# Four reorderings in a two-layer decoder kernel: ScalarE's gates, two memsets on another engine, an earlier mask copy, and VectorE's order in the cross attention

## The chip, the cores and the metric

One core of a Trainium2 chip (trn2) runs the whole kernel. The metric is the device time of one execution in microseconds (us). The engines are named as the profile names them: PE is TensorE (PEld its weight loads), DVE is VectorE, ACT is ScalarE, POOL is GpSimd, SP is SyncE, which only issues transfers here.

## The reference, cut to what matters

Eight sequences of 256 tokens and 512 features pass through six sublayers, each followed by a residual sum and a layer norm. A context of 256 tokens by 256 features feeds the two cross attentions.

```python
x = _layernorm(x + _L0_attn_ref(x, ...))     # 16 heads of 128, causal, rotary, gated keys and values
x = _layernorm(x + _L0_xattn_ref(x, ctx))    # 32 heads of 16, rotary on both sides, all 256 context rows
x = _layernorm(x + _L0_ffn_ref(x, ...))      # mixed LoRA experts
x = _layernorm(x + _L1_attn_ref(x, ...))     # 16 heads of 32, causal
x = _layernorm(x + _L1_xattn_ref(x, ctx, mask))   # 16 query heads, 8 key heads of 128
x = _layernorm(x + _L1_ffn_ref(x, ...))      # ternary weights, int8-like activations
```

The first sublayer's gates are `jax.nn.log_sigmoid(x @ Wg.T)`, summed over time. The cross attentions are plain softmax attention. The last sublayer rounds its weights to -1, 0 or 1 by comparing them with a threshold that comes from the mean of their absolute values.

## The kernel before, in words

Each sublayer is a function (`attn0`, `xattn0`, `ffn0`, `attn1`, `xattn1`, `ffn1`) with a block of its own: every engine has an instruction list written out by Python loops, and the engines meet only through semaphores. Between blocks all engines meet. Products are made of float16 halves (`three`: high by high, high by low, low by high), so nearly every tensor is split: ACT copies the high half, DVE subtracts it from the source to get the low half.

**`attn0`** runs over steps `t`, one head per step, 16 steps per sequence. At step `t` the engines do work of several heads at different lags: scores of head `t`, transposes of the probabilities of head `t-2` (`turn_p`), values of head `t-3` (`pv`). `hi_o` (L713 to L715) is ACT's copy of the output of `pv`; `lo_o` (L799 to L801) is DVE's subtraction after it, and the next `pv` waits for it, because the output bank is single. Once per sequence, at the step with `t = 16b - 10`, ACT also computes the gates of sequence b: Abs, Exp, Ln (L749 to L753). DVE's order in that step ends with `lo_o` and, from the third sequence on (b = 2 to 7), the two layer-norm writes `normal` (L846) of an earlier one. `rowmax` (L779, L780) of the next head comes after them, and `expo` on ACT (L708, L710) waits for `rowmax`.

**`xattn0`** is `small_attention` with tag `c0` and `HB` = 2 (only then do the two big memsets exist; `attn1` has `HB` = 1). Before its loop POOL clears six small tiles (L1139 to L1147) and then two halves of `kS`, each 64 partitions by 8192 float16 elements (L1151, L1152). In the loop's first steps DVE makes low halves of the weights that stream in (`own.low`, L236), rotates the keys and queries (`rotate_parts`, L1485 to L1496), POOL adds the two parts (`add_parts`, L1159), ACT makes the high half (`stack_hi`, L1386), POOL the low half (`stack_lo`, L1166), and PE transposes the result. ACT's list has the weights' high halves (`own.high`, L217) and `stack_hi` in one order.

**`xattn1`** (tag `c1`) handles one sequence `b` after the other. First come 16 projections `i` (4 of keys, 4 of values, 8 of queries); from `i = 12` on, the first two heads' scores are mixed in. Then a loop over `i` from 2 does, per step: on PE `scores(i)`, `turn_p(i-2)`, `pv(i-3)`, `project(i-5)`; on ACT `hi_p(i-2)`, `expo(i)`, `hi_o(i-3)`; on DVE `rowmax(i)` (L2286), `lo_p(i-2)` (L2352), `lo_o(i-3)` (L2357), `invert(i)` (L2294); on POOL the division of the probabilities (L2099), which waits for `invert` and which `turn_p` waits for (L2111). In sequences 1 to 4 DVE also sums absolute weights in some steps (L232), and in the last sequence (b = 7) it turns weights into -1, 0, 1: each step has one piece. The pieces alternate between the kind `sign`, for which ACT first takes sign and absolute value (`feed.high`, L220 and L223, at the end of ACT's step) and DVE needs one instruction (L239), and the kind `signs`, which takes DVE two (L243, L246) and ACT none. `see(b+1)` on POOL copies the mask of the next sequence's context rows (L2091); it waits for

```python
                def see(b):
                    after(pool, s.pr_lo, b, 0)
```

that is, until DVE has finished all 16 projections of the sequence before.

Of the kernel before, what the change touches and what calls it, by code (L numbers as in the profile page):

```python
# [16 lines left out]
P = 128  # L17
B = 8
# [321 lines left out]
def attn0(nc, G, W):  # L340
# [11 lines left out]
    with Scope(nc, "a0", G.low) as sc:  # L352
# [68 lines left out]
        def head(t, lag):  # L421

            return t - lag if 0 <= t - lag < B * H else None
# [38 lines left out]
        with nc.Block() as block:  # L462
# [223 lines left out]
            @block.scalar  # L686
            def _(act):
                def turned(key, out):
                    act.wait_ge(s.t_ready, turn_no[key] + 1)
                    act.copy(out, turn_bank(key)[:, :].rearrange("p (k t) -> p k t", k=HC)).then_inc(s.t_hi, 1)  # L690

                def hi_p(a):
                    b, h = divmod(a, H)
                    T = turn_bank(("p", b, h))
                    act.wait_ge(s.t_ready, turn_no["p", b, h] + 1)
                    if a >= 2:
                        act.wait_ge(s.o_ready, a - 1)
                    for m in range(NT):
                        last = act.mul(pT[0][:, a % 2, m, m * P:N], T[:, m * N + m * P:(m + 1) * N],  # L699
                                       kvh_t[:, b % 2, m, H + h:H + h + 1])  # L700
                    last.then_inc(s.t_hi, 1)

                def expo(a):
                    r, S = a % NPB, bank(("s", *divmod(a, H)))
                    act.wait_ge(s.m_ready, a + 1)
                    if a >= NPB:
                        act.wait_ge(s.t_ready, turn_no[("p", *divmod(a - NPB, H))] + 1)
                    act.activation(prob[:, r, 0, 0:P], S[:, 0:P], ACT.Exp, bias=negmax[:, r, 0:1],  # L708
                                   accum_out=sums[:, r, 0:1])
                    act.activation(prob[:, r, 1, :], S[:, N:2 * N], ACT.Exp, bias=negmax[:, r, 1:2],  # L710
                                   accum_out=sums[:, r, 1:2]).then_inc(s.e_ready, 1)

                def hi_o(a):  # L713
                    act.wait_ge(s.o_ready, a + 1)
                    act.copy(oT[0][:, a % H, :], O[:, 0:N]).then_inc(s.o_hi, 1)  # L715

                def made(key):
                    act.wait_ge(s.x_ready, x_no[key] + 1)
                    return bank(key)

                for t in range(FIRST, LAST):
                    for b, j in due(t, AT_K):
                        c, n = divmod(j, NT)
                        turned(("k", b, j), kT[0][:, c * HC:(c + 1) * HC, n * P:(n + 1) * P])
                    if head(t, 0) is not None:
                        expo(head(t, 0))
                    for b, _ in due(t, (AT_GATES,), 2):
                        act.wait_ge(s.g_sum, b + 1)
                        act.activation(g_fac[:, :], g_cum[:, 0:N], ACT.Exp).then_inc(s.g_exp, 1)
                    if head(t, TURN_P) is not None:  # L730
                        hi_p(head(t, TURN_P))
                    for b, j in due(t, AT_Q, SPLIT_Q):
                        no = 8 * b + j
                        act.wait_ge(s.q_ready, no + 1)
                        act.copy(qT[0][:, 2 * j:2 * j + 2, :], heads2(q_rot[:, no % 2, :])).then_inc(s.q_hi, 1)
                    for b, n in due(t, AT_X):
                        ps = made(("x", b, n))
                        act.copy(xT[0][:, b % 2, :, n * P:(n + 1) * P], ps[:, :].rearrange("p (k t) -> p k t", k=KE))\
                            .then_inc(s.x_hi, 1)
                    for b, _ in due(t, (AT_KV,)):  # L740
                        ps = made(("kv", b, 0))[:, :].rearrange("p (n d) -> p n d", n=NT)
                        act.copy(v[0][:, b % 2, :, :], ps[:, :, D:2 * D]).then_inc(s.v_hi, 1)
                    if head(t, PV) is not None:
                        hi_o(head(t, PV))
                    for b, _ in due(t, (AT_GATES,)):
                        ps = made(("gates", b, 0))
                        if b:
                            act.wait_ge(s.g_sum, b)
                        act.activation(g_abs[:, :], ps[0:2 * H, N:2 * N], ACT.Abs).then_inc(s.g_act, 1)  # L749
                        act.wait_ge(s.g_act, 3 * b + 1)  # L750
                        act.activation(g_abs[:, :], g_abs[:, :], ACT.Exp, scale=-1.0).then_inc(s.g_act, 1)
                        act.wait_ge(s.g_act, 3 * b + 2)
                        act.activation(g_log[:, :], g_abs[:, :], ACT.Ln, bias=1.0).then_inc(s.g_act, 1)  # L753
                    if t in OWN:
                        own.high(act, OWN[t])
                    if t == AT_Q[0] + 3:
                        tables.sines(act)
# [205 lines left out]
def small_attention(nc, G, W, tag, H, D, KVH, causal, from_ctx, bias_dram, at, w, low, fed=None):  # L963
# [19 lines left out]
    with Scope(nc, tag, low) as sc:  # L983
# [124 lines left out]
        with nc.Block() as block:  # L1108
# [29 lines left out]
            def _(pool):  # L1138
# [6 lines left out]
                pool.memset(k_stack[:, :, :, 3, 0:1], SHIFT).then_inc(s.zeroed, 1)  # L1145
                pool.memset(v_ones[0][:, :, :, :, D:VW], 1.0).then_inc(s.zeroed, 1)
                pool.memset(v_ones[1][:, :, :, :, D:VW], 0.0).then_inc(s.zeroed, 1)  # L1147
                if HB > 1:
                    halves = kS[:, :, :, :].rearrange("p c (j e) n -> p c j e n", e=HB)
                    pool.wait_ge(s.zeroed, 6)  # L1150
                    pool.memset(halves[GD:P, :, :, 0, :], 0.0).then_inc(s.zeroed, 1)  # L1151
                    pool.memset(halves[0:GD, :, :, 1, :], 0.0).then_inc(s.zeroed, 1)  # L1152
                    pool.wait_ge(s.zeroed, 8)

                def add_parts(b, kind, n):
                    u = unit(b, kind, n)
# [287 lines left out]
            def _(dve):  # L1444
# [105 lines left out]
                def normalize(b, n):  # L1550
                    dve.wait_ge(s.rstd_ready, NT * b + n + 1)
                    dve.tensor_scalar(G.x[:, b * NT + n, :], G.r[:, n, :], G.mv[:, n, 0:1], G.rstd[:, n:n + 1],
                                      ALU.subtract, ALU.mult).then_inc(s.x_done, 1)

                if not from_ctx:
                    dve.wait_ge(s.zeroed, 8 if HB > 1 else 6)
                for t in range(FIRST, LAST):
# [433 lines left out]
def xattn1(nc, G, W):  # L1991
# [4 lines left out]
    with Scope(nc, "c1", G.low, G.c1_at) as sc:  # L1996
# [72 lines left out]
        with nc.Block() as block:  # L2069
# [15 lines left out]
            @block.gpsimd  # L2085
            def _(pool):
                pool.wait_ge(masks_ready, 1)

                def see(b):
                    after(pool, s.pr_lo, b, 0)  # L2090
                    pool.tensor_copy(seen_now[:, :], seen_col[:, bass.ds(b * NT, NT)]).then_inc(s.seen_ready.handle, 1)  # L2091

                see(0)
                for b in range(B):
                    for h in range(H):
                        if h == 4 and b + 1 < B:
                            see(b + 1)
                        after(pool, s.i_ready, b, h + 1)
                        pool.tensor_tensor(  # L2099
                            prob[:, h % NPB, :, :], prob[:, h % NPB, :, :],  # L2100
                            inv[:, h % NPB, :].rearrange("p (n a) -> p n a", a=1).broadcast_to([P, NT, N]),
                            ALU.mult).then_inc(s.p_ready.handle, 1)
                    for n in range(NT):
                        rstd_on_pool(pool, s, b, n, G)
# [100 lines left out]
            def _(act):  # L2205
# [9 lines left out]
                for b in range(B):  # L2215
                    after(act, s.seen_ready, b, 1)
                    for i in range(NPR):
# [11 lines left out]
                        last.then_inc(s.pr_hi.handle, 1)  # L2229
                        if b == 0 and i % 2:  # L2230
                            feed.high(act, 1)
                        if i == Q0 + 4 or i == Q0 + 6:
                            expo(b, (i - Q0 - 4) // 2)
                    if b == 1:
                        feed.high(act, NSUM)

# [26 lines left out]
            def _(dve):  # L2263
# [26 lines left out]
                def invert(b, h):  # L2290
                    after(dve, s.e_ready, b, h + 1)
                    if h >= NPB:
                        after(dve, s.p_ready, b, h - NPB + 1)
                    dve.reciprocal(inv[:, h % NPB, :], sums[:, h % NPB, :]).then_inc(s.i_ready.handle, 1)  # L2294
# [19 lines left out]
                for b in range(B):  # L2314
                    after(dve, s.seen_ready, b, 1)
                    for i in range(NPR):
# [17 lines left out]
                            measure(b - 1, i)  # L2334
                        elif b and 2 * NT <= i < 3 * NT:
                            normalize(dve, s, b - 1, i - 2 * NT, G)
                        if i == Q0 + 3 or i == Q0 + 5:
                            rowmax(b, (i - Q0 - 3) // 2)
                        if i == Q0 + 5 or i == Q0 + 7:
                            invert(b, (i - Q0 - 5) // 2)  # L2340
                        if b == 0 and i % 2:
                            feed.low(dve, 1)
                        if b == B - 1 and i == 1:
# [16 lines left out]
                    for i in range(2, H + 3):  # L2360
                        if i < H:
                            rowmax(b, i)
                        if i < H + 2:
                            lo_p(i - 2)
                        if 1 <= b <= 4 and 4 <= i < 16 and i % 2:
                            feed.low(dve, 1)
                        if b == B - 1:
                            feed.low(dve, SIGNS[i - 1])
                        if i >= 3:
                            lo_o(i - 3)  # L2370
                        if i < H:
                            invert(b, i)
                    if b == 5:
                        then(dve.memset(total[:, :], 0.0))
                        for i in range(3):
# [614 lines left out]
```

## Time and profile before

| what | value |
|---|---|
| median of three runs | 3103.91 us (3098.8 to 3104.59) |
| the profiled execution, its own time | 3103.91 us |
| its span, first to last instruction | 3102.1 us |
| PE busy | 2771.2 us, 89% |
| DVE busy | 2062.5 us, 66% |
| ACT busy | 1725.8 us, 56% |
| POOL busy | 1543.1 us, 50% |
| mean granted TensorE clock | 0.963 of full speed |

By the timeline `attn0` lasts until about 687 us, `xattn0` from 691.6 (POOL's first memset) to about 1190, `xattn1` from about 2136 to about 2817. The table's shares are means over stages of different kinds; the prediction reads single stretches instead. In the timeline a row has its start, its duration, engine, line, operation, and in square brackets the idle time of the engine before it with what ended it. Rows of one engine overlap a little, so the distance between starts tells more than a duration.

### The profile page before, as it was taken

How to read it: one execution, taken by the hardware profiler on the slowest of the kernel's cores; microseconds unless marked ns; L12 is line 12 of the kernel's file. 1: busy time of each engine (PE TensorE's matmuls, PEld its weight loads, DVE VectorE, ACT ScalarE, POOL GpSimd, SP SyncE). 2: the span in 40 equal slices, each digit the busy share in tenths (PEclk: the TensorE clock that was granted, in tenths of full speed). 3: DMA queues.
4: the chain of work that ended last, by engine and by line, in shares of the span. 5: the costliest groups of instructions: out<-in, count | busy, mean ns of one | idle time of the engine just before them, and what ended most of it. 6: DMA issues, size and time to landing. Idle time of an engine off the chain costs nothing. (4 is left out here: it accounts for less than half of the span.)

```text
span 3102.1 us, 65193 instructions
## 1 busy us (share of the span) xinstructions
PE 2771.2 (89%) x25058; PEld 2034.6 (66%) x25058; DVE 2062.5 (66%) x4829; ACT 1725.8 (56%) x3747; POOL 1543.1 (50%) x1605
## 2 busy tenths in 40 slices
PE   6999999976888886999999978998999999995787
PEld 4777777753666664777777756666777777762343
DVE  7777777766777775755555546776566665566886
ACT  5555555544878785433333337774455445455896
POOL 3555555545888884554444424553222222213675
PEclk8999999998999997999999989999999999998999
DMA  5000000000000003100000011102011110013000
GB/s 180 27 1 1 1 1 1 2 14 32 2 2 2 2 2 121 53 8 8 1 1 1 1 38 42 36 2 72 9 42 42 42 42 1 1 55 102 14 21 28
DMA packets 47385, 81.94 MB, mean 26 GB/s; under 512 B 5987, under 2 KB 16229, under 8 KB 46949
## 3 DMA queue, kind: packets, MB, share of 16 engines
q1 hardware_dynamic: 47076, 77.77, 7.4%
q8 instruction: 201, 3.29, 0.4%
q14 instruction: 108, 0.88, 0.1%
HBM read 73.44 MB, written 4.19 MB: 25 GB/s over the span
## 5 line engine op out<-in xcount | busy, mean ns | idle before, releaser
L2099 POOL TENSOR_TENSOR c_prob<-c_prob,c_inv 128x512 f32<-128x512 f32 x128 | 133.9, 1046 | 430.4 <-DVE c_inv L2294 430.4
L1171 POOL TENSOR_TENSOR c_pT<-c_prob,c_pT 128x512 f16<-128x512 f32 x256 | 295.3, 1168 | 54.4 <-ACT c_pT L1100 53.5
L1371 ACT ACTIVATE c_prob<-psT 128x512 f32<-128x512 f32 x256 | 155.5, 607 | 79.6 <-PE psT L1300 55.5
L1171 POOL TENSOR_TENSOR a_pT<-a_prob,a_pT 128x384 f16<-128x384 f32 x128 | 120.7, 949 | 155.7 <-ACT a_pT L1100 155.3
L794 DVE SCALAR_TENSOR_TENSOR a_pT<-psT,a_kvh_t,a_pT 128x256 f16<-128x256 f32 (+1 forms) x256 | 94.8, 412 | 145.7 <-ACT a_pT L699 145.7
L491 POOL TENSOR_TENSOR a_q_rot<-a_q_cos,a_q_sin 128x512 f32<-128x512 f32 x64 | 85.2, 1330 | 201.1 <-DVE a_q_sin L812 201.1
L1460 DVE TENSOR_REDUCE c_peak<-psS 128x2 f32<-128x512 f32 x256 | 169.0, 685 | 10.5 <-PE psS L1279 8.5
L1100 ACT CAST c_pT<-c_prob 128x512 f16<-128x512 f32 x256 | 158.9, 621 | 0.0
L2210 ACT ACTIVATE c_prob<-c_prob,c_negmax 128x256 f32<-128x256 f32 x256 | 127.7, 501 | 29.1 <-DVE c_negmax L2286 28.9
L1279 PE MATMUL psS<-c_kS,c_qS 128*128 128x256 f16 x512 | 100.8, 280 | 45.1 <-DVE c_peak L1460 39.7
L1721 POOL TENSOR_TENSOR f_ch<-f_h,f_c 128x256 f32<-128x256 f32 x88 | 72.1, 819 | 134.4 <-DVE f_h L1960 134.4
L1965 DVE TENSOR_TENSOR f_chs<-f_ch,f_chs 128x768 f16<-128x768 f32 x88 | 107.6, 1223 | 32.9 <-ACT f_chs L1879 32.2
L2241 ACT CAST c_pT<-psT 128x512 f16<-128x512 f32 x128 | 74.8, 584 | 90.6 <-PE psT L2111 90.2
L1300 PE MATMUL psT<-c_qS,c_kS 128*128 128x256 f16 x512 | 102.8, 284 | 10.7 <-ACT c_prob L1371 9.6
L1863 ACT ACTIVATE f_sil<-psS 128x256 f32<-128x256 f32 x48 | 18.4, 384 | 166.6 <-PE psS L119 166.6
L2476 POOL TENSOR_TENSOR f_hg<-f_h,f_g 128x512 f32<-128x512 f32 x64 | 81.4, 1273 | 55.6 <-DVE f_h L2689 55.6
L1722 POOL TENSOR_TENSOR f_ch<-f_ch 128x256 f32<-128x256 f32 x88 | 104.8, 1191 | 6.9
L2352 DVE TENSOR_TENSOR c_pT<-psT,c_pT 128x512 f16<-128x512 f32 x128 | 88.3, 690 | 29.4 <-ACT c_pT L2241 26.8
L708 ACT ACTIVATE a_prob<-psS,a_negmax 128x128 f32<-128x128 f32 x84 | 30.9, 368 | 137.3 <-DVE a_negmax L780 137.2
L117 PE MATMUL psO<-c_v_ones,c_pT 128*128 128x17 f16 x1024 | 103.5, 172 | 2.1 <-POOL c_pT L1171 2.1
L117 PE MATMUL psS<-f_xT,f_wug 128*128 128x256 f16 x384 | 105.1, 274 | 0.0
L118 PE MATMUL psS<-f_xT,f_wug 128*128 128x256 f16 x384 | 105.0, 273 | 0.0
(640 smaller groups left out, 11472.0 us busy)
## 6 DMA issues: line engine op xcount, KB each, us to landing
c_feed<-in_L_ffn_w1T SPq DMA_DIRECT2D x16, 512.0 KB, 3.6
c_feed<-in_L_ffn_w2T SPq DMA_DIRECT2D x16, 512.0 KB, 3.5
x_all<-in_x SPq DMA_DIRECT2D x8, 512.0 KB, 7.3
a_ring<-in_L_attn_WqT SPq DMA_DIRECT2D x8, 512.0 KB, 5.5
a_ring<-in_L_attn_WoutT SPq DMA_DIRECT2D x8, 512.0 KB, 4.0
a_feed<-in_L_xattn_Wq SPq DMA_DIRECT2D x8, 512.0 KB, 3.7
c_feed<-in_L_xattn_Wo SPq DMA_DIRECT2D x8, 512.0 KB, 4.1
c_feed<-in_L_ffn_w3T SPq DMA_DIRECT2D x8, 512.0 KB, 3.6
```

What stands on the lines that cost most here:

```text
L117: pe.matmul(out, a_hi, b_hi, start=first, stop=False, skip_group_check=True)
L118: pe.matmul(out, a_hi, b_lo, start=False, stop=False, skip_group_check=True)
L1100: copy(pT[0][:, c % NPH, :], prob[:, c % NPX, :]).then_inc(p_high(c)[0], 1)
L1171: pool.tensor_tensor(pT[1][:, c % NPH, :], prob[:, c % NPX, :], pT[0][:, c % NPH, :], ALU.subtract)\
L1279: last = pe.matmul(S[:, first:first + w], qS[:, b % 2, h // HB, n * P:(n + 1) * P], kS[:, b % 2, k_of(h), 0:w], start=True, stop=not causa ...
L1300: last = pe.matmul(out, kS[:, b % 2, k_of(h), m * P:(m + 1) * P], qS[:, b % 2, h // HB, q0:N], start=True, stop=by_row, skip_group_check=True)
L1371: act.activation(prob[:, c % NPX, :], ST[c % 2][:, 0:EW], ACT.Exp).then_inc(s.e_done, 1)
L1460: dve.tensor_reduce(top, S, X_AXIS, ALU.max).then_inc(s.m_done, 1)
L1722: pool.tensor_tensor(ch[:, r, 2, :], ch[:, r, 0, :], ch[:, r, 1, :], ALU.add)\
L1965: dve.tensor_tensor(chs[1][:, t % 2, :, :], ch[:, t % 2, :, :], chs[0][:, t % 2, :, :], ALU.subtract).then_inc(s.ch_lo.handle, 1)
L2099: pool.tensor_tensor(prob[:, h % NPB, :, :], prob[:, h % NPB, :, :], inv[:, h % NPB, :].rearrange("p (n a) -> p n a", a=1).broadcast_to([P ...
L2210: last = act.activation(prob[:, r, n, :], prob[:, r, n, :], ACT.Exp, scale=-1.0, bias=negmax[:, r, n:n + 1], accum_out=sums[:, r, n:n + 1])
```

## The change

1. `attn0`, ACT: `hi_o` of a step comes after the gates of that step, not before them.
2. `small_attention` with `HB` > 1: the two memsets of `kS` are DVE's first instructions, not POOL's seventh and eighth; POOL's waits around them go.
3. `xattn1`, POOL: `see(b+1)` comes ahead of the first head's division, not ahead of the fifth's.
4. `xattn1`, ACT and DVE, projections: `expo(0)` and `expo(1)` one projection later; `rowmax(0)` and `rowmax(1)` one projection later; `invert(0)` after the low half of projection 14 and not 13; `invert(1)` moves from projection 15 into the loop.
5. `xattn1`, DVE, loop: `invert(i-1)` right after `rowmax(i)`, where `invert(i)` stood last in the step; the weight pieces after `lo_o`, not before; in the last sequence the piece of a step is taken in the same step in which ACT prepares it (`SIGNS[i]`), not in the next.

```diff
-                    if head(t, PV) is not None:
-                        hi_o(head(t, PV))
                     for b, _ in due(t, (AT_GATES,)):
...
                         act.activation(g_log[:, :], g_abs[:, :], ACT.Ln, bias=1.0).then_inc(s.g_act, 1)
+                    if head(t, PV) is not None:
+                        hi_o(head(t, PV))
...
-                if HB > 1:
-                    halves = kS[:, :, :, :].rearrange("p c (j e) n -> p c j e n", e=HB)
-                    pool.wait_ge(s.zeroed, 6)
-                    pool.memset(halves[GD:P, :, :, 0, :], 0.0).then_inc(s.zeroed, 1)
-                    pool.memset(halves[0:GD, :, :, 1, :], 0.0).then_inc(s.zeroed, 1)
-                    pool.wait_ge(s.zeroed, 8)
...
+                if HB > 1:
+                    halves = kS[:, :, :, :].rearrange("p c (j e) n -> p c j e n", e=HB)
+                    dve.memset(halves[GD:P, :, :, 0, :], 0.0).then_inc(s.zeroed, 1)
+                    dve.memset(halves[0:GD, :, :, 1, :], 0.0).then_inc(s.zeroed, 1)
                 if not from_ctx:
                     dve.wait_ge(s.zeroed, 8 if HB > 1 else 6)
...
                 for b in range(B):
+                    if b + 1 < B:
+                        see(b + 1)
                     for h in range(H):
-                        if h == 4 and b + 1 < B:
-                            see(b + 1)
                         after(pool, s.i_ready, b, h + 1)
...
-                        if i == Q0 + 4 or i == Q0 + 6:
-                            expo(b, (i - Q0 - 4) // 2)
+                        if i == Q0 + 5 or i == Q0 + 7:
+                            expo(b, (i - Q0 - 5) // 2)
...
-                        if i == Q0 + 3 or i == Q0 + 5:
-                            rowmax(b, (i - Q0 - 3) // 2)
-                        if i == Q0 + 5 or i == Q0 + 7:
-                            invert(b, (i - Q0 - 5) // 2)
+                        if i == Q0 + 4:
+                            rowmax(b, 0)
+                        elif i == Q0 + 6:
+                            rowmax(b, 1)
+                            invert(b, 0)
...
                     for i in range(2, H + 3):
                         if i < H:
                             rowmax(b, i)
+                        if i <= H:
+                            invert(b, i - 1)
                         if i < H + 2:
                             lo_p(i - 2)
+                        if i >= 3:
+                            lo_o(i - 3)
                         if 1 <= b <= 4 and 4 <= i < 16 and i % 2:
                             feed.low(dve, 1)
                         if b == B - 1:
-                            feed.low(dve, SIGNS[i - 1])
-                        if i >= 3:
-                            lo_o(i - 3)
-                        if i < H:
-                            invert(b, i)
+                            feed.low(dve, SIGNS[i])
```

## Rows read from the trace of the kernel before

**Rows 1.** Timeline of `attn0`, the gates step of sequence 3, all engines.

```profile
248.50 0.40 ACT L715 CAST a_qT<-psO 128x256 f16<-128x256 f32 x1
249.78 0.40 DVE L801 TENSOR_TENSOR a_qT<-psO,a_qT 128x256 f16<-128x256 f32 x1
250.90 0.42 ACT L753 ACTIVATE a_g_log<-a_g_abs 32x256 f32<-32x256 f32 x1
251.70 0.27 DVE L779 TENSOR_REDUCE a_negmax<-psS 128x1 f32<-128x128 f32 x1
252.62 0.37 ACT L708 ACTIVATE a_prob<-psS,a_negmax 128x128 f32<-128x128 f32 x1
257.45 0.28 PE L117 MATMUL psO<-a_pT,a_v 128*128 128x256 f16 x1 [1.33 <-DVE a_qT L801]
```

**Rows 2.** Timeline of the start of `xattn0`, all engines.

```profile
692.68 1.23 DVE L236 TENSOR_TENSOR c_wkv<-c_ring,c_wkv 128x1024 f16<-128x1024 f32 x1 [5.39 <-ACT c_wkv L217]
695.34 6.92 POOL L1151 MEMSET c_kS<- 64x8192 f16 x1
699.30 0.06 DVE L1496 MEMSET junk<- 128x1 f32 x1
709.31 1.26 POOL L1159 TENSOR_TENSOR c_part<-c_part 128x512 f32<-128x512 f32 x1
715.29 0.61 PE L117 MATMUL psP<-c_wq,c_xT 128*128 128x512 f16 x1 [8.20 <-DVE c_part L1493]
```

**Rows 3.** Groups of DVE instructions by line and shape: count, busy us, mean ns, idle before.

```profile
L1485 DVE TENSOR_TENSOR c_part<-psP,c_rope 128x512 f32<-128x512 f32 x32 | 21.9, 685 | 37.3 <-PE psP L119 37.3
L1361 DVE COPY c_kS<-psP 64x1024 f16<-64x1024 f16 x32 | 21.6, 674 | 0.1
L1491 DVE TENSOR_TENSOR c_part<-psP,c_rope 128x256 f32<-128x256 f32 x32 | 13.4, 420 | 0.0
L1513 DVE MEMSET a_q_stack<- 128x16 f16 x16 | 1.2, 72 | 0.0
```

**Rows 4.** Timeline of `xattn1`, sequence 2, where the projections end.

```profile
2340.53 0.60 PE L2111 MATMUL psT<-ident,c_prob 128*128 128x128 f32 x4
2340.70 0.69 DVE L2331 SCALAR_TENSOR_TENSOR c_qT<-psP,c_qT 128x512 f16<-128x512 f32 x1 [1.93 <-ACT c_qT L2228]
2341.55 1.04 POOL L2099 TENSOR_TENSOR c_prob<-c_prob,c_inv 128x512 f32<-128x512 f32 x1 [4.17 <-DVE c_inv L2294]
2342.64 0.66 PE L2111 MATMUL psT<-ident,c_prob 128*128 128x128 f32 x4 [0.86 <-POOL c_prob L2099]
```

**Rows 5.** Windows of `xattn1`: stretch, busy (count) PE PEld DVE ACT POOL, clock, DMA.

```profile
2320.00:2400.00 80.00, 78.43 (x601) 59.33 (x599) 50.50 (x146) 40.05 (x113) 17.85 (x19) 1.00 0.12 41
2763.47:2797.97 34.50, 31.26 (x214) 20.54 (x213) 32.95 (x86) 27.87 (x70) 10.39 (x10) 1.00 0.45 153
```

**Rows 6.** Timeline of `xattn1`, last sequence, ACT and DVE in two steps.

```profile
2770.77 0.41 DVE L2286 CUSTOM_DVE_ANT_0 c_prob<-psS,c_hide_rows 128x256 f32<-128x256 f32 x1
2771.57 0.51 ACT L2210 ACTIVATE c_prob<-c_prob,c_negmax 128x256 f32<-128x256 f32 x1 [1.30 <-DVE c_negmax L2286]
2772.57 0.35 ACT L2246 CAST c_qT<-psO 128x256 f16<-128x256 f32 x1
2774.03 0.42 DVE L2357 TENSOR_TENSOR c_qT<-psO,c_qT 128x256 f16<-128x256 f32 x1
2774.87 0.57 ACT L2241 CAST c_pT<-psT 128x512 f16<-128x512 f32 x1
2776.07 1.27 DVE L239 SCALAR_TENSOR_TENSOR f_wq<-c_feed,thr,f_wq 128x1024 f16<-128x1024 f32 x1
2777.27 0.42 DVE L2357 TENSOR_TENSOR c_qT<-psO,c_qT 128x256 f16<-128x256 f32 x1
2778.95 0.74 DVE L243 TENSOR_SCALAR c_larger<-c_feed,thr 128x1024 f16<-128x1024 f32 x1
2780.93 0.42 DVE L2357 TENSOR_TENSOR c_qT<-psO,c_qT 128x256 f16<-128x256 f32 x1
```

## The prediction

> **What bounds the kernel now.** I read the page's busy shares first, then the waits of each changed stage and its windows, then timelines around each edited place. PE has the largest share, but the views say more: in the loop of `xattn1` PE is busy 78.43 of 80 us at granted clock 1.00 [rows 5], so there only the missing 1.57 us can be won, and every new wait of PE is paid in full. The start of `xattn0` is different: PE stands still for 8.20 us, and the reader should follow why: POOL's addition (L1159) [rows 2] starts at 709.31 although DVE finished its parts at 699.30 plus 0.06, because POOL is in its two memsets of 6.92 us each. The last sequence of `xattn1` is the third kind: there DVE's own list sets the pace, 3.24 us from one `lo_o` to the next and 3.66 us to the one after, 6.90 us for two heads [rows 6].
>
> The profiled execution took 3103.91 us, the median of the three runs, so the sum is made on that number. A change of 0.2%, 6 us, is about what can be told from none.
>
> **Edit 1, gates before `hi_o`.** Nothing is added or removed. At a gates step ACT reaches `hi_o` at 248.50 with `pv` already done, and the gates' last operation starts at 250.90, 0.42 long, of which `hi_o` ahead of them had used 0.27 [rows 1]. So `hi_o` starts at about 251.05, 2.55 late, and ends at about 251.4. On DVE `lo_o` stood at 249.78; it now starts at 251.4, 1.6 late. Queued behind it are the two layer-norm writes and `rowmax`, which goes from 251.70 to 253.35. ACT's `expo` started at 252.62, held by a function table load rather than by `rowmax`, which gives 0.25 of cover; it now starts at about 254.0, 1.4 late. From it the lateness runs through `hi_p`, `lo_p`, DVE's three rotation instructions and `lo_o` to the `pv` at 257.45, which already waits 1.33 for DVE: that wait grows by 1.4, and PE, which fills nearly every gap afterwards, has no place to win it back. Six sequences (b = 2 to 7) have the layer-norm writes in this step; in sequence 1 they are absent and the table load covers the rest. Sum: 6 x 1.4 = **+8.3 us**. Bounds: 0 if later gaps absorb it, 6 x 1.6 = +10 if the table load moves with it.
>
> **Edit 2, the memsets on DVE.** Removed from POOL: two instructions of 6.92, so that L1159 could start at 699.4, 9.9 us earlier. Added to DVE: two memsets of 64x8192 in front of everything. DVE idles from the block's start (691.6) to 692.68, so 1.1 us are covered; the rest delays `own.low`, and behind it the first weight halves, the first key projection on PE, the rotation, and only then POOL's addition. No row shows a long memset on DVE. From below, the fastest kind of element in the rows is the float16 copy of 1024 in 674 ns, 0.66 ns each: 5.4 us a memset. From above, an element costs (685 - 420) / 256 = 1.03 ns: 8.5 us [rows 3]. Memset's own rows, 72 ns for 16 elements [rows 3] and 0.06 us for one [rows 2], give 0.8 ns: 6.6 us. They are small and rounded, and nearer to the plain instruction's 1.03 than to the copy's 0.66, so I take 8.5. Then DVE starts `own.low` at 708.7, 16.0 late; POOL's addition comes at 699.4 + 16.0 = 715.4 instead of 709.31. Following the chain on (ACT's `stack_hi` sits in one queue with the weights' high halves, which are late by DVE too) the first queries are rotated 6.3 later. Sum: **+6.3 us**; with 6.6 us a memset +2.5, with 5.4 about 0. Ten DMA fetches wait on `own.done` and move with DVE; the ring of four is full at the start, so they only keep pace.
>
> The Trainium skill, "VectorE: DVE Perf Modes", section "Zero memsets can be issued as uint32 (trn2)", says that a VectorE memset takes a cycle for each element whatever its type, and that a zero fill of 2-byte elements can be issued as half as many 4-byte ones. By its first half a memset here would take about 8.5 us (an estimate) and the sum would stay; by its second half, if it applied here, 4.3 us, and the edit would give about -2. POOL's row in rows 2 names 8192 float16 elements, so on POOL it was not narrowed.
>
> **Edit 3, `see(b+1)` first.** The copy is nothing; the wait is the cost. It needs the low half of projection 15 on DVE, at 2340.70 plus 0.69 [rows 4], and behind it in POOL's queue is now the division for head 0, which PE's first `turn_p` waits for. Before, that division was long done and the `turn_p` ran at 2340.53. Now: copy 2341.4, division 2341.6 to 2342.65, `turn_p(0)` at 2342.7: PE waits 2.17. The waits that exist in this stretch (0.86 at 2342.64 and a like one two heads later, together the 1.57 of rows 5) change: walking the heads 1 to 4 with the durations of the timeline and the new DVE order (edit 5), I get PE waits of 0.5, 0.5 and 0.7, after which PE is again the slowest. PE reaches head 4 later by 1.8. Sequences 0 to 6 have it, the last has no `see`. Sum: 7 x 1.8 = **+12.6 us**. Bounds: 7 x 0.6 = +4 if only the 2.17 replaces the 1.54, 7 x 2.2 = +15 if nothing of the old waits goes.
>
> **Edit 4** costs nothing by itself: `rowmax(0)` and `expo(0)` have whole projections of PE between them and their first user, `turn_p(0)` after projection 15; PE's projections 12 to 15 are the cover, and without it each would cost what it moves, one projection.
>
> **Edit 5, order in the loop.** Two heads keep PE busy for 31.26 / 5 = 6.25 us (the second row of [rows 5] spans five pairs). In steps without a weight piece DVE, busy 50.50 of 80 us, stays inside that: hidden by PE. With a sum (24 of them, in six steps of sequences 1 to 4) `rowmax`, `expo`, `hi_o`, `lo_o`, sum, `rowmax` now form one ring, because the piece stands behind `lo_o`; with the terms below two steps of it take about as long as that, so 0 to +1 us in all, which I leave to the range.
>
> In the last sequence the ring decides [rows 6]. `rowmax` to `expo` 0.80 (2770.77 to 2771.57); `expo` to `hi_o` 1.00; from `hi_o`'s start to the end of ACT's `feed.high` 2.30 (2772.57 to 2774.87). In a `sign` step DVE now wants the piece in the same step, so it waits for those 2.30 and 0.05, takes 1.20 for it (2776.07 to 2777.27), then `rowmax` and `expo` 0.80 + 1.00: 5.35 us. In a `signs` step: `hi_o` 0.38, `lo_o` 0.38, piece 1.98 (2778.95 to 2780.93), 0.80 + 1.00: 4.55. Two heads take 9.9 instead of 6.90. Before, the piece ran between `lo_p` and `lo_o`, beside ACT's `expo`; that cover is gone. Steps 4 to 15 are six pairs: 6 x 3.0 = 18.0; steps 2, 3 and 16 to 18 by the same walk 1.4. Sum: **+19.4 us**. Bounds: if the wait for `feed.high` were hidden, a `sign` step takes 0.38 + 0.38 + 1.20 + 1.80 = 3.8, a pair 8.3, in all +9; PE's clock could make it worse (below).
>
> **Sum**: 8.3 + 6.3 + 12.6 + 19.4 = 46.6; 3103.9 + 46.6 = **3151 us**, +1.5%.
>
> **The rivals.**
> (a) *Narrow memset.* DVE fills faster than a plain element; `xattn0` starts 0 to 2 earlier instead of 6.3 later. For it: copies of float16 at 0.66 ns. Against: memset's own 0.8. Time: 3143.
> (b) *The last sequence costs half or less*, because some wait in my ring is off: 3151 - 10 to 15 = 3136 to 3141. For it: my walk stacks semaphore hops. Against: every term is a distance between rows.
> (c) *PE's clock falls in the last sequence.* PE would be busy only 6.25 of 9.9 us [rows 5]. After the 8.20 idle of rows 2 a matmul of 512 columns takes 0.61 us, and the granted clock in such a stretch is the lower level. At the lower level a pair needs up to 12.5 us of PE, above the ring's 9.9: up to 7 x 2.6 = +18. For it: a gap would come in each step. Against: each is only about 2 us long. Time: 3155 to 3169.
> (d) *Faster.* POOL is let go earlier: `invert` no longer waits behind `lo_p`, the piece and `lo_o`, so `turn_p`'s waits vanish. Its place is the loop of `xattn1`, its price the 1.57 per sequence and the last one's waits, about 16 us in all; it decides if `invert` was held by DVE's queue rather than by `rowmax` of the next head, and if the ring above does not exist. Then edit 3's order costs nothing too. Against: DVE does `invert` in the new order one `rowmax` later than before where it had not waited. Time: 3088 to 3100.
> (e) *No change*: the losses of edits 1 and 3 are swallowed by waits elsewhere; needs all of them: 3104.
>
> **How the numbers follow.** Forecast 3151 within 3144 to 3158: 0.50. (a) 0.13, (b) 0.17, (c) 0.14, (d) 0.03, (e) 0.03. The range that leaves out 2 in 10 runs from 3128 to 3168: it takes in (a), (b) and (c), also both (a) and (b), and the low bounds of edits 1 and 3 one at a time. Faster by over 0.2%: 0.03; within: 0.03; slower: 0.94.
>
> **What the changed kernel's profile would show.** Edit 1: `lo_o` at a gates step about 1.6 later after `pv`, and PE's wait before L117 in the next step but one 2.7 instead of 1.33, six times. Edit 2: two DVE MEMSET rows of about 8.5, the first PE matmul of `xattn0` 16 later in the block and POOL's first L1159 6 later, the 8.20 wait gone. Edit 3: PE waiting about 2.2 at the first L2111 of seven sequences. Edit 5: `lo_o` to `lo_o` over two heads 9.9 in the last sequence, DVE waiting about 2 for ACT L223 every second step. I would be wrong most of all if that ring ran in parallel somewhere, or if PE found slack after its delays.

## The result and the profile after

The kernel after takes 3153.95 us, median of four runs (3152.18 to 3158.23), the kernel before 3104.25 (3098.8 to 3107.06): ratio 1.0163, 95% interval 1.015 to 1.0174, slower by 50 us. 3151 was forecast. The profiled execution took 3152.63 us with a span of 3150.9, 48.8 longer than before. From marks that both traces have:

| stretch (mark at its end) | before | after | longer by |
|---|---|---|---|
| `attn0` (first memset of `xattn0`) | 691.59 | 696.80 | 5.2 |
| `xattn0` (first logits of `ffn0`) | 1210.58 | 1217.16 | 1.4 |
| `ffn0`, `attn1` (first mask copy of `xattn1`) | 2140.37 | 2149.11 | 2.2 |
| `xattn1`, sequences 0 to 6 (layer norm of sequence 6 on POOL, in the projections of 7) | 2727.07 | 2755.94 | 20.1 |
| `xattn1`, sequence 7 (its layer norm) | 2816.48 | 2865.72 | 20.4 |
| the rest (end of the span) | 3102.1 | 3150.9 | -0.4 |

The 2.2 is no effect of the change: the same stretch took 929.6 to 933.1 us in the fourteen traces of this case, and no kernel differs there. Nor is the 1.4 by itself: `xattn0` took 516.4 to 519.5 us in five traces with the memsets as before and 519.5 to 520.4 in six with them moved. Lines move up by two or more after the edits: L2099, L2111, L2294 and L2357 of before are L2097, L2109, L2292 and L2356 here, L1159 is L1153.

**`attn0`**, timeline at the gates step of [rows 1] (start, duration, engine, line):

```profile
250.80 0.35 ACT L715 CAST a_qT<-psO 128x256 f16<-128x256 f32 x1
251.18 0.42 DVE L801 TENSOR_TENSOR a_qT<-psO,a_qT 128x256 f16<-128x256 f32 x1 [1.75 <-ACT a_qT L715]
251.52 0.99 DVE L846 TENSOR_SCALAR x_all<-ln_r,ln_mv,ln_rstd 128x512 f32<-128x512 f32 x2
253.08 0.37 ACT L708 ACTIVATE a_prob<-psS,a_negmax 128x128 f32<-128x128 f32 x1 [0.63 <-DVE a_negmax L780]
257.91 0.28 PE L117 MATMUL psO<-a_pT,a_v 128*128 128x256 f16 x1 [1.61 <-DVE a_qT L801]
```

This trace runs 0.16 ahead of the one before here. So `lo_o` is 1.56 late, as forecast, but `expo` only 0.62, and `pv` 0.62: PE's wait is 1.61 where it was 1.33. The two layer-norm writes behind `lo_o` took 1.67 us before, beside POOL's multiply; now they come after it and take 0.99.

**Start of `xattn0`**, against [rows 2]:

```profile
697.72 3.47 DVE L1551 MEMSET c_kS<- 64x4096 uint32 x1 [5.22 <-PEq L95]
702.10 3.47 DVE L1552 MEMSET c_kS<- 64x4096 uint32 x1 [0.91 <-issue]
705.50 1.15 DVE L236 TENSOR_TENSOR c_wkv<-c_ring,c_wkv 128x1024 f16<-128x1024 f32 x1
707.84 0.61 PE L117 MATMUL psP<-c_wkv,c_cT 128*128 128x512 f16 x1 [19.52 <-DVE c_cT L236]
712.25 2.11 POOL L1153 TENSOR_TENSOR c_part<-c_part 128x512 f32<-128x512 f32 x1 [11.77 <-DVE junk L1490]
```

The memsets are rows of 4096 uint32, not 8192 float16: DVE reaches `own.low` 8.7 us after the block's start (696.80), not the 17.1 of the forecast. PE's first matmul comes 7.5 later in the block than before, not 16. POOL's addition comes 15.45 after the start, where before it was 17.72, and PE's wait of 8.20 is gone.

**`xattn1`**, end of the projections of sequence 2, against [rows 4]:

```profile
2355.10 0.69 DVE L2329 SCALAR_TENSOR_TENSOR c_qT<-psP,c_qT 128x512 f16<-128x512 f32 x1 [1.17 <-ACT c_qT L2226]
2355.86 0.19 POOL L2089 COPY c_seen_now<-c_seen_col 128x2 f32<-128x2 f32 x1 [28.09 <-DVE c_qT L2329]
2356.00 2.04 POOL L2097 TENSOR_TENSOR c_prob<-c_prob,c_inv 128x512 f32<-128x512 f32 x2
2357.09 0.66 PE L2109 MATMUL psT<-ident,c_prob 128*128 128x128 f32 x4 [2.00 <-POOL c_prob L2097]
2361.03 0.66 PE L2109 MATMUL psT<-ident,c_prob 128*128 128x128 f32 x4 [0.40 <-POOL c_prob L2097]
2363.56 0.66 PE L2109 MATMUL psT<-ident,c_prob 128*128 128x128 f32 x4 [0.56 <-POOL c_prob L2097]
```

The first `turn_p` now waits 2.00 for POOL (2.17 was forecast). The row at 2357.09 is the first `turn_p`, those at 2361.03 and 2363.56 are the third and the fourth. From where it could have run, 2355.09, to the fourth at 2363.56 are 8.47 us; before, 2340.53 to 2347.28, 6.75. The difference is 1.7.

**Windows**, as in [rows 5]: 80 us of the loop of `xattn1`, and five pairs of heads of the last sequence (PE, PEld, DVE, ACT, POOL busy, clock, DMA):

```profile
2336.00:2416.00 80.00, 76.37 (x579) 56.79 (x578) 48.39 (x144) 39.35 (x111) 17.85 (x19) 1.00 0.12 41
2796.64:2846.39 49.75, 37.00 (x220) 23.27 (x220) 33.92 (x86) 28.89 (x71) 10.40 (x10) 0.89 0.33 106
```

**Last sequence**, two steps, against [rows 6]:

```profile
2795.72 0.42 DVE L2284 CUSTOM_DVE_ANT_0 c_prob<-psS,c_hide_rows 128x256 f32<-128x256 f32 x1
2797.90 0.42 DVE L2356 TENSOR_TENSOR c_qT<-psO,c_qT 128x256 f16<-128x256 f32 x1 [0.75 <-ACT c_qT L2244]
2798.86 1.06 ACT L223 ACTIVATE c_feed<-c_feed 128x1024 f32<-128x1024 f32 x1
2799.95 1.28 DVE L239 SCALAR_TENSOR_TENSOR f_wq<-c_feed,thr,f_wq 128x1024 f16<-128x1024 f32 x1 [1.63 <-ACT c_feed L223]
2801.15 0.42 DVE L2284 CUSTOM_DVE_ANT_0 c_prob<-psS,c_hide_rows 128x256 f32<-128x256 f32 x1
2803.34 0.42 DVE L2356 TENSOR_TENSOR c_qT<-psO,c_qT 128x256 f16<-128x256 f32 x1 [0.75 <-ACT c_qT L2244]
2805.67 0.42 DVE L2284 CUSTOM_DVE_ANT_0 c_prob<-psS,c_hide_rows 128x256 f32<-128x256 f32 x1
```

The ring of the forecast is there: a `sign` step of 5.43 (2795.72 to 2801.15; 5.35 forecast), with DVE idle 1.63 for ACT, and a `signs` step of 4.52 (4.55 forecast). Two heads take 9.95 us.

### The profile page after: what moved, and what is told of

The parts are those of the page before. It is cut to its first block and busy times, and to the rows that moved or that the text cites. A ratio compares the mean times of both kernels' runs of the same rounds, so it can differ in the third digit from the quotient of the medians.

```text
span 3150.9 us, 65193 instructions
## 1 busy us (share of the span) xinstructions
PE 2784.8 (88%) x25058; PEld 2038.7 (65%) x25058; DVE 2068.8 (66%) x4831; ACT 1731.4 (55%) x3747; POOL 1530.0 (49%) x1603
## 5 line engine op out<-in xcount | busy, mean ns | idle before, releaser
L2097 POOL TENSOR_TENSOR c_prob<-c_prob,c_inv 128x512 f32<-128x512 f32 x128 | 133.0, 1041 | 271.7 <-DVE c_inv L2292 271.7
L2109 PE MATMUL psT<-ident,c_prob 128*128 128x128 f32 x512 | 82.2, 284 | 44.4 <-POOL c_prob L2097 44.4
L2356 DVE TENSOR_TENSOR c_qT<-psO,c_qT 128x256 f16<-128x256 f32 x128 | 54.2, 424 | 78.7 <-ACT c_qT L2244 78.7
```

What stands on the lines that cost most here:

```text
L2097: pool.tensor_tensor(prob[:, h % NPB, :, :], prob[:, h % NPB, :, :], inv[:, h % NPB, :].rearrange("p (n a) -> p n a", a=1).broadcast_to([P ...
```

## The experiments

All ratios are to the kernel before on the same chip, with the 95% interval. The traces of these kernels tell more than their times: a sequence of `xattn1`, from POOL's first layer-norm instruction (L330) of one sequence to that of the next, repeats within 0.02 us where nothing disturbs it (sequence 6 is 0.12 to 0.15 longer in every such kernel). What disturbs it is PE's granted clock: in some sequences it falls to the lower of its two levels, 1.2 instead of 2.4 GHz, behind the longest wait. Where two numbers stand, the first is for sequences with weight sums. A star marks a value with such a fall in it; the last sequence has stretches at the lower clock in some kernels, and no star.

| kernel | one of sequences 1 to 6, us | last sequence, us |
|---|---|---|
| before | 83.14 | 89.41 |
| see alone | 84.83, with and without a fall | 89.39 |
| order alone | 84.10 | 92.19 |
| after, pieces and sums back | 85.35* | 92.18 |
| after, sums back | 85.35* | 110.08 |
| after, see back | 85.27 / 84.10 | 109.96 |
| after, lag back | 86.18 / 85.50* | 98.00 |
| after | 86.22 / 85.02 | 109.78 |
| early invert | 82.77 | 88.99 |

**Edit 1 alone**, on before (its diff is the first of the change).

> The kernel before with edit 1 alone: in attn0 ACT takes the gates ahead of hi_o. Theory A (the trace after): lo_o at a gates step comes 1.56 us later, but the layer-norm writes behind it run faster (0.99 instead of 1.67 us for two) and expo starts only 0.6 late, so each of seven sequences loses about 0.64 us: +4.5 us in all, 3109. Theory B (the prediction's term): 1.4 us in each of six sequences, +8.3 us. Theory C: the 5 us that the trace after shows in attn0 are drift of PE's granted clock and not the order: 0. In the trace: PE's wait for L801 1.6 us once per sequence under A, 2.7 under B.

3110.95 us, 1.0022 (1.0013 to 1.0032): +7. In its trace there are 79.50 us from one sequence's Ln (L753) to the next where before has 78.87, so 0.62 a sequence as in A, in six of them (A had seven), 3.7 in all. The remainder is the clock: past the first 100 us four stretches of `attn0` show a fallen one (three of 0.66 to 0.75 over five us, and a longer one near 645), where before has two, and a period with such a stretch takes 80.6. The trace after has three. This is not C's drift, for it comes with the edit. `attn0` ends at 689.6 to 693.0 us in the seven traces of kernels without edit 1, which have one to three such stretches, and at 696.2 to 697.7 in the seven with it, which have three or four: 5.8 us apart in the mean, of which 3.7 are the order and two more falls of 1.1 the rest.

**Edit 2 alone**, on before.

> The kernel before with edit 2 alone: the two big memsets first on DVE. Theory A (the trace after): they go out as 64x4096 uint32, 3.47 us each, so DVE's own.low is late by 7.8 us and POOL's first addition comes 2.3 us earlier; the first scores stand where they stood, 0 to +1 us in all, 3104 to 3105. Theory B (the prediction's term): +6.3 us, from 8.5 us a memset. The times can tell +6 from 0, not 0 from 1.

3105.5 us, 1.0003 (0.9994 to 1.0012). First scores 43.3 us after the block's start, 43.8 before. Theory A.

**Edit 3 alone**, on before.

> The kernel before with edit 3 alone: the copy of the next sequence's mask ahead of the first head's division in xattn1. Theory A: the whole cost of the start of a sequence's loop belongs to this edit: PE waits 2.0 to 2.2 us at turn_p(0) and loses 1.7 to 1.8 in each of seven sequences, +12 to +13 us, 3116. Theory B: in the old order of VectorE the division of head 1 is ready right behind that of head 0, so that the new wait of 2.2 only takes the place of the two old ones (0.86 and 0.68): 0.6 in each, +4 us, 3108.

3112.81 us, 1.0031 (1.0019 to 1.0043): +9, and +11.2 by the trace of `xattn1`. Sequence 0 loses 0.3 and the others 1.7 to 2.2, so A in kind, though the time lies between the two. Three waits stand in sequence 3:

```profile
2433.20 0.66 PE L2111 MATMUL psT<-ident,c_prob 128*128 128x128 f32 x4 [2.00 <-POOL c_prob L2099]
2435.26 0.28 PE L117 MATMUL psO<-c_pT,c_v 128*128 128x256 f16 x1 [0.31 <-DVE c_pT L2352]
2439.48 0.66 PE L2111 MATMUL psT<-ident,c_prob 128*128 128x128 f32 x4 [0.67 <-POOL c_prob L2099]
```

PE is idle for 3.10 us in this sequence and was for 1.57 before. In four of the seven sequences (2, 4, 5 and 6) the clock falls behind the wait of 2.00, as in sequence 2, whose window (PE, PEld, DVE, ACT, POOL busy, clock, DMA) stands here ahead of the same one in sequence 3:

```profile
2345.00:2350.00 5.00, 3.00 (x18) 2.30 (x16) 1.84 (x7) 1.62 (x5) 2.17 (x3) 0.79 0.00 0
2430.00:2435.00 5.00, 2.94 (x25) 2.27 (x23) 1.93 (x7) 1.71 (x5) 2.18 (x3) 1.00 0.00 0
```

The slower PE then reaches the later waits when they are over or nearly so: in sequence 5 only the 2.00 is left, and it takes 84.83 us like sequences 1 and 3 without a fall.

**Order of `rowmax`, `expo` and `invert` alone**, on before: edit 4 and, of edit 5,

```diff
                             rowmax(b, i)
+                        if i <= H:
+                            invert(b, i - 1)
                         if i < H + 2:
                             lo_p(i - 2)
...
-                        if i < H:
-                            invert(b, i)
```

> The kernel before with edit 4 and the part of edit 5 that moves invert: expo, rowmax and invert of xattn1 in the new order, the weight sums, the weight pieces and the mask copy where they were. Theory A: by itself this costs nothing in sequences 0 to 6 (the waits at the second and fourth turn_p keep their sum of about 1.5 us within 0.4), and in the last sequence the divisions come earlier and PE's waits of 0.40 go: -4 to +2 us, 3100 to 3106. Theory B (the rival Faster of the prediction, cut down to its place): the waits of 1.54 us go in every sequence and the last gains too, -11 to -15 us, 3090. Theory C: invert one rowmax later makes every first division later, +0.4 to +0.9 in each sequence, +3 to +6 us.

3112.41 us, 1.0029 (1.0017 to 1.0041): +8. Theory C in kind, and above its +3 to +6: a sequence loses 0.96, and the last one 2.8 where A had a gain and C nothing of its own. PE's two old waits have grown from 0.86 and 0.68 to

```profile
2344.74 0.66 PE L2111 MATMUL psT<-ident,c_prob 128*128 128x128 f32 x4 [1.30 <-POOL c_prob L2099]
2349.65 0.66 PE L2111 MATMUL psT<-ident,c_prob 128*128 128x128 f32 x4 [1.20 <-POOL c_prob L2099]
```

because `invert(1)` has moved behind `rowmax(2)`: it starts 1.29 us after the start of the last projection's low half, where that was 0.61 before. This is the opposite of the rival *Faster*, on its own ground. Edit 4 and the loop's order were not run apart from each other.

**After, see back**: edit 3 undone.

> The kernel after with edit 3 undone: the mask copy ahead of the fifth head's division again. Theory A (from the run of the new order alone, 84.10 us a sequence, and the trace after, 85.02 without sums): see costs only 0.9 us a sequence on top of the new order, so -6 to -7 us against after, 3147. Theory B (the prediction's term taken for this edit alone): -12.6 us, 3141.

3145.86 us, 1.0134 (1.0115 to 1.0152), 8 less than after. By the trace `xattn1` is 9.6 shorter: 2.2 in the first sequence, 0.9 to 1.0 in sequences 2, 3 and 5, as A has it, and 1.4 to 1.8 in 1, 4 and 6, where the clock falls in the trace after and not here. Between A and B.

**After, sums back**: only the line of the weight sums ahead of `lo_o`.

> The kernel after with only the weight sums of sequences 1 to 4 ahead of lo_o again. Theory A (trace after): sequences 1 to 4 take 86.2 to 86.8 us against 85.02 of sequence 5, because the sum behind lo_o delays the next rowmax: they fall to 85.0, -5 us, 3149. Theory B (the prediction, 0 to +1 in all): no change that can be told, sequences 1 to 4 stay above 86 for another reason, such as the transfers that run beside them.

3148.8 us, 1.0146 (1.0132 to 1.016), and `xattn1` 5.2 shorter, 4.5 of it in sequences 1 to 4: A. Sequences 1 to 5 take 85.34 to 85.37 and not A's 85.0, and here the clock falls behind the wait of 2.00 in every one of them.

**After, pieces and sums back**:

```diff
+                        if 1 <= b <= 4 and 4 <= i < 16 and i % 2:
+                            feed.low(dve, 1)
+                        if b == B - 1:
+                            feed.low(dve, SIGNS[i - 1])
                         if i >= 3:
                             lo_o(i - 3)
-                        if 1 <= b <= 4 and 4 <= i < 16 and i % 2:
-                            feed.low(dve, 1)
-                        if b == B - 1:
-                            feed.low(dve, SIGNS[i])
```

> The kernel after with the weight pieces of the last sequence ahead of lo_o and one step behind ACT again, the new order of invert kept. (The sums stand ahead of lo_o too.) Theory A: the last sequence falls from 109.8 us to the 92.2 of the run of the new order alone, -17.6 us, and with the sums' -5 about 3131. Theory B: part of the 109.8 is the order of invert in this sequence or PE's lower clock, so it stays above 96: 3135 or more.

3126.92 us, 1.0076 (1.0063 to 1.009). Last sequence 92.18: A. The time is 4 below A's 3131, and the trace is 3.5 shorter ahead of `xattn1`, where the kernels don't differ.

**After, lag back**: `SIGNS[i]` to `SIGNS[i - 1]`, still behind `lo_o`.

> The kernel after with the pieces of the last sequence one step behind ACT again, but still behind lo_o. Theory A (the prediction's lower bound): DVE no longer waits for ACT's feed.high, a sign step takes 3.8 us and not 5.4, a pair 8.3 and not 9.95, the last sequence 99 to 100 us and not 109.8: -10 us, 3144. Theory B: the place behind lo_o is all that counts and the same-step wait was hidden by it: 0 to -2 us. Theory C: the wait for ACT is all that counts: about -17 us.

3140.7 us, 1.0117 (1.0101 to 1.0134). A, a little beyond its 99 to 100 us: 98.0, and a pair of heads takes 8.23:

```profile
2800.38 1.28 DVE L239 SCALAR_TENSOR_TENSOR f_wq<-c_feed,thr,f_wq 128x1024 f16<-128x1024 f32 x1
2804.10 0.74 DVE L243 TENSOR_SCALAR c_larger<-c_feed,thr 128x1024 f16<-128x1024 f32 x1
2808.61 1.27 DVE L239 SCALAR_TENSOR_TENSOR f_wq<-c_feed,thr,f_wq 128x1024 f16<-128x1024 f32 x1
```

So the last sequence's 20.4 us are 2.8 for the order of `invert`, 5.8 for the place behind `lo_o` and 11.8 for the wait for ACT in the same step.

**After, wide memsets**: `0.0` to `-0.0` in DVE's two memsets.

> The kernel after with the two memsets of DVE writing minus zero, a value that is equal to zero in every product but is left as float16, so 8192 elements a row and not 4096 words. Theory A (the narrowing alone made the prediction's 8.5 us too long): at 0.848 ns an element, the rate of the 3.47 us for 4096 words, each takes 6.9 us, DVE starts own.low 6.9 us later than after, POOL's first addition comes 22.4 us after the block's start and not 15.45, and xattn0 loses 3 to 7 us against after: 3157 to 3161. Theory B (a float16 element of a memset costs about 1.03 ns, as the prediction took): 8.5 us each, 5 to 10 us lost, 3159 to 3164. Theory C: the type does not matter, the fill goes by bytes: 3.5 us each and 3154.

3161.07 us, 1.0179 (1.0165 to 1.0193), in the range of A and of B.

```profile
699.16 6.88 DVE L1551 MEMSET c_kS<- 64x8192 f16 x1 [6.08 <-issue]
707.81 6.88 DVE L1552 MEMSET c_kS<- 64x8192 f16 x1 [1.76 <-issue]
714.62 1.15 DVE L236 TENSOR_TENSOR c_wkv<-c_ring,c_wkv 128x1024 f16<-128x1024 f32 x1
721.36 2.12 POOL L1153 TENSOR_TENSOR c_part<-c_part 128x512 f32<-128x512 f32 x1 [20.30 <-DVE junk L1490]
```

The durations are A's 6.9, the distance between the starts is B's: 8.65 us. The block starts at 697.39, so `own.low` stands 17.2 and the addition 24.0 behind it, which the forecast had at 17.1 and 23.8. First scores come 51.2 after the start, 7.5 later than before; against after, the whole of `xattn0` is 10.0 longer in the trace and the time 5 to 7.

**Before, POOL's memsets in words**: `kS[:, :, :, :].bitcast(U32)` in the view that both fill, nothing moved.

> The kernel before with POOL's two memsets addressed as 4096 uint32 words a row, nothing else changed. Theory A (POOL's fill goes by elements, 0.845 ns each): 3.46 us each, POOL's first addition comes at 10.8 us after the block's start and not 17.7, and PE's wait of 8.20 us shrinks to about 1.3: -5 to -7 us, 3098. Theory B (POOL fills by bytes): 6.92 us each as before, 3104. Theory C: the addition comes earlier but the next wait, for the weights or for ACT's stack_hi, takes its place: -1 to -3 us.

3098.87 us, 0.9977 (0.9967 to 0.9987).

```profile
693.38 3.51 POOL L1151 MEMSET c_kS<- 64x4096 uint32 x1
696.94 3.51 POOL L1152 MEMSET c_kS<- 64x4096 uint32 x1
700.53 1.44 POOL L1159 TENSOR_TENSOR c_part<-c_part 128x512 f32<-128x512 f32 x1
706.70 0.39 PE L117 MATMUL psP<-c_wq,c_xT 128*128 128x512 f16 x1 [2.42 <-DVE c_part L1493]
```

Theory A: PE's 8.20 became 2.42 (A had 1.3), `xattn0` is 6.5 shorter.

**Before, early invert**:

```diff
                     for i in range(NPR):
+                        if i == Q0 + 7:
+                            invert(b, 1)
                         after(dve, s.pr_hi, b, i + 1)
...
-                        if i == Q0 + 5 or i == Q0 + 7:
-                            invert(b, (i - Q0 - 5) // 2)
+                        if i == Q0 + 5:
+                            invert(b, 0)
...
+                        if i < H:
+                            invert(b, i)
                         if i >= 3:
                             lo_o(i - 3)
-                        if i < H:
-                            invert(b, i)
```

> The kernel before with two inverts of xattn1 moved: invert(1) ahead of the low half of projection 15 and not behind it, and in the loop invert(i) ahead of lo_o(i-3), since expo(i) ends on ACT before hi_o(i-3) does. Theory A: the waits of PE at the second and fourth turn_p (0.86 and 0.68 us) were DVE's queue ahead of invert; both shrink or go, -0.8 to -1.5 us in each of eight sequences, and in the last one the divisions' waits of 0.40 go too: -7 to -14 us, 3090 to 3097. Theory B: the scores and rowmax set these waits, invert only follows: 0 to -3 us.

3101.49 us, 0.9987 (0.9978 to 0.9996). The wait of 0.86 at the second `turn_p` is gone, as in A, but the gain is B's: 0.37 a sequence, since a new wait stands one step on, and a rest of the old one behind it:

```profile
2340.36 1.04 POOL L2099 TENSOR_TENSOR c_prob<-c_prob,c_inv 128x512 f32<-128x512 f32 x1 [1.92 <-DVE c_inv L2294]
2343.80 0.28 PE L117 MATMUL psO<-c_pT,c_v 128*128 128x256 f16 x1 [0.52 <-DVE c_pT L2354]
2345.63 0.66 PE L2111 MATMUL psT<-ident,c_prob 128*128 128x128 f32 x4 [0.35 <-POOL c_prob L2099]
```

**The two together**, on before.

> The two last kernels together, on the kernel before. Theory A: the stages don't touch, so the gains add: -12 to -20 us, 3084 to 3092. Theory B: one of them gains nothing (its own Theory B or C) and the sum is that of the other.

3093.22 us, 0.996 (0.9946 to 0.9973): faster than both kernels. The gains add (3 + 6 us within the interval of 8 to 17), though less than A had hoped from the first.

## Why the prediction was near, and where it failed

The time lay 3 us above the forecast and well inside the range, but not every term held. That the total came so near is luck: errors of 8 us and more stood on either side.

- **Edit 1**, +8.3 forecast (six times 1.4 is 8.4), 5.2 in the trace after, 7 alone (4 to 10), 5.8 in the mean of the traces. `lo_o` was 1.6 late as said. The step that failed is the next: `expo` was put 1.4 late and came 0.62 late, because the layer-norm writes got shorter by 0.7 when they no longer ran beside POOL. The wait of 2.7 that the text promised was 1.61. So the order costs 3.7; the rest is the clock, which falls more often behind the longer wait and which the term had not.
- **Edit 2**, +6.3 forecast, 1.4 in the trace after, nothing that can be told alone. The failed step is the price "from the plain instruction's 1.03": per element it was right (8.65 us with minus zero, which delays the first scores by 7.5), but the zero fill went out as half as many words, 4.35 us each, and the delay shrank with it. This was the mechanism of rival (a), though not its 3143, since other terms were too small. It is the rule that stood beside the sum: the Trainium skill, "VectorE: DVE Perf Modes", section "Zero memsets can be issued as uint32 (trn2)", says that a memset takes a cycle for each element and that a zero fill can be issued as 4-byte words. The trace agrees with it: 4.38 us from start to start for 4096 words is 1.07 ns a word. What made me keep the other price was POOL's row of float16 in [rows 2]; it shows what POOL was given, which was no evidence of what DVE would be.
- **Edits 3 and 4 and the loop's new order**, +12.6 and 0 to +1 forecast, 20.1 measured. The walk of the first heads was good: 1.7 by the rows above against 1.8, and 1.88 for the whole of sequence 5 (85.02 against 83.14), which has neither sums nor a fall of the clock. Three things were off. "Edit 4 costs nothing" left out what `invert(1)` behind `rowmax(2)` does: edit 4 with the loop's order costs 0.96 a sequence alone, and see, 1.69 alone, only 0.92 on top of it. The sums were put at 0 to +1 and cost 1.2 a sequence (86.22 against 85.02, and 85.27 against 84.10), 4.7 in four: a late `rowmax` lengthens each pair from 6.08 to 6.18 us, and the last `turn_p` of a sequence waits 0.36 for POOL. And the term had no clock: in the trace after it falls behind the wait of 2.00 in sequences 1, 4 and 6, which are 0.4 to 0.9 longer for it, 1.9 in all. With 2.15 in sequence 0 and 1.88 in each of six this adds up to the 20.1 within 0.2.
- **Last sequence**, +19.4 forecast, 20.4 measured; its two steps came within 0.1 us. The lower bound of a pair without the wait, 8.3, was 8.23 in the run with the lag back. The 2.8 for the order of `invert` was not in the sum as such.
- **Rivals.** (b), (d) and (e) did not happen; (a) did in kind, as above. The mechanism of (c) did, its price did not: between 2795 and 2835 the clock was at 0.84 to 0.86, but PE was busy 8.0 of 10 us at most, the pairs there take 9.95 us, and so do those behind 2835 with the clock at 1.00.

The total was near only because an edit 2 that was 5 too dear and an edit 1 that was 3 too dear stood against 7.5 too little for order and sums, 1 too little for the last sequence, and 2 of variation in stages that were not touched.

## What to carry to other kernels

When two instructions change places on an engine that is half idle, ask which of them the busiest engine waits for: edits 1, 3, 4 and 5 each put something that could wait ahead of something that could not, and PE at 98% paid most of it: of the new waits directly, and in some sequences again by a lower clock behind them. A producer's piece taken in the same step instead of the next turned two queues that ran side by side into one ring (11.8 of the 20.4 us). And before a slow memset is moved to another engine, write it in wider words where it stands: that gained 6 us, the move nothing.

## What the hardware showed beyond this

- **A long memset on DVE costs more than its row's duration.** 4096 words: 3.47 us recorded, 4.38 from start to start. 8192 float16 elements: 6.88 recorded, 8.65 from start to start. The difference is shown as idle time "issue" before the second row, 0.91 and 1.76 us, and the first row starts as long after the block's start (0.92 and 1.77). It grows with the length, so it looks like a part of the memset, which is argued and not shown. POOL's 3.51 us are followed by the next start after 3.56. Price such a row of DVE with the idle time before it.
- **The clock can fall after a wait of under 2 us, and need not.** In the trace after, the same wait of 1.61 stands at 257.91 and at 337.41; only behind the second does the clock fall (windows as above):

```profile
255.00:260.00 5.00, 2.57 (x22) 1.62 (x20) 3.99 (x10) 1.96 (x8) 2.14 (x3) 1.00 0.00 0
260.00:265.00 5.00, 4.85 (x47) 4.36 (x48) 4.67 (x11) 3.02 (x11) 3.75 (x5) 1.00 0.01 3
335.00:340.00 5.00, 2.42 (x22) 1.74 (x20) 3.72 (x9) 2.09 (x8) 2.23 (x3) 0.95 0.00 0
340.00:345.00 5.00, 5.00 (x38) 4.02 (x37) 4.67 (x11) 2.10 (x9) 3.64 (x4) 0.71 0.00 0
```

  Such a fall to the lower level costs 1.1 us in `attn0` (a period of gates of 80.6 instead of 79.50). There PE's matmuls of 256 columns start 0.21 us apart, and otherwise 0.11. In `xattn1` a fall costs from nothing to 0.9 us, because the waits behind it shrink: with see alone two sequences take 84.83 without a fall and four take 84.83 to 85.37 with one, and in the trace after sequences with sums take 86.22 without and 86.66 and 86.79 with one.
- **DVE and POOL lengthen each other.** The two writes of L846 took 1.67 us beside POOL's L508 (before, 249.82 to 251.04) and 0.99 alone; POOL's addition took 2.11 at 712.25 beside DVE's L236, which reads two tiles, and 1.26 otherwise [rows 2]. The Trainium skill, "SBUF — State Buffer", section "SBUF: two separate sides", has the two engines share a pair of ports that a DVE instruction with two SBUF inputs holds against a POOL instruction that reads SBUF; the second case agrees.
